# A two-layer decoder on one core: the shared expert leaves the dispatch and stands wholly beside the combination

## The chip, the cores and the metric

The kernel runs on one core of one Trainium2 chip, as one program. The metric is the time of one execution in microseconds (us) on the device; lower is better. TensorE multiplies matrices (PE in the profile; PEld is its weight load), VectorE is DVE, ScalarE is ACT, GpSimd is POOL, and SyncE (SP) issues most of the DMAs.

## The reference, cut to what matters

The program is a decoder of two layers over x of 16 batches x 128 rows x 512 columns. Each layer is self-attention, cross-attention and a mixture of experts (MoE), and after each of the three there is `x = layernorm(x + part(x))`. The change lies in the first layer's MoE alone:

```python
# T = 2048 tokens, D = 512, E = 32 experts, I = 256, K = 4, capacity C = ceil(1.25 * T / E) = 80
topk_idx, topk_w = _router(x, router_w, e_bias)      # 4 experts for each token
# each expert takes its first 80 tokens; what is past its capacity is dropped
Xp = x[slots_token].reshape(E, C, d)
Y = einsum(silu(Xp @ W_gate) * (Xp @ W_up), W_down)
out = zeros((T, d)).at[slots_token].add(Y.reshape(EC, d) * slots_w[:, None])
shared = silu(x @ shared_gate.T) * (x @ shared_up.T) @ shared_down.T     # every token
return out + shared
# and around it: x = layernorm(x + that)
```

The shared expert needs nothing from the router, from the dispatch or from the experts: only x. The combination needs all three.

## The kernel before, in words

The kernel is written by hand in stages. Each stage is a block in which every engine has its own instruction stream, ordered by semaphores. At the end of a block all engines meet in a barrier, so a stage lasts as long as its slowest engine. A semaphore starts with a lead (`head_start`), so that a wait on a step that lies before the first one, such as `done(-1)`, passes at once.

In the first layer's MoE the order of the stages is:

1. `logits_only` ("c"): the router's logits. SP also loads the weights of the first 8 of the 32 experts.
2. `route` ("cr"): VectorE works out weights and target rows for the four choices of each token.
3. `dispatch` ("cd"): GpSimd issues 64 indirect DMAs (16 batches x 4 choices, L1605), each scattering the 128 rows of a batch of `xall` into `packed`. Rows out of bounds are skipped. Then it waits until all have landed. Beside it, in the same block, the shared expert is computed for batches 0 to 7 (`half(0)`).
4. `capped_experts` ("m"): 32 experts of 80 rows each: gate, up and down products, results to `result`. SP loads the remaining experts' weights into a ring of 8.
5. `combine` ("cc"): for each batch GpSimd gathers four sets of 128 rows of `result` (L2094, 64 indirect DMAs in all, four batches in flight). VectorE multiplies and adds them onto `base` (four L2123), takes the statistics (L2127, L2130), GpSimd works out 1/sqrt (L2100, L2102), VectorE normalizes (L2135) and SP stores. Beside it the shared expert is computed for batches 8 to 15 (`half(8)`).

`SharedExpert` writes `base = xall + shared(xall)` for `COUNT = 8` batches from `first` on. For batch k TensorE transposes x (`turn_x`, 4 transposes, L1380), makes the gate product (`up`, 32 matmuls, L1387, into bank pG), then the down product of the batch before (`down`, 8 records, L1395, into pO), then the up product (32 matmuls, L1387, into pU). ScalarE takes silu out of pG into `gate` (L1357) and copies the transposed x out of pX (L1360). VectorE multiplies `h = gate * pU` (L1365, `hidden`) and adds pO and x into `base` (L1370, `add`). There is one buffer for each of `gate` and `h`, and two for the transposed x. Each use loads the shared expert's three weights of 1 MB again.

In the combination VectorE's order is written out by hand: at every second batch b it does `hidden` of shared batch b/2 and `add` of the one before; then `tile(b)` (the four multiply-adds and the statistics) and `normed(b - 1)`. TensorE has one order for both uses.

The next stage, the second layer's self-attention ("d"), begins with SP's load of `d_xin` (L777). The second layer's MoE ("fr", "fd", "n", "fc") uses the same `dispatch` and `combine` with no shared expert; there `dispatch` issues 32 indirect DMAs and nothing runs beside it.

Of the kernel before, what the change touches and what calls it, by code (L numbers as in the profile page):

```python
# [16 lines left out]
P = 128  # L17
D = 512
C = D // P
B = 16  # L20
# [5 lines left out]
def done(n):  # L26

    return n + 1 + LEAD
# [7 lines left out]
class Stage:  # L39
# [3 lines left out]
    def __init__(self, nc, ctx, name):  # L43
        self.nc, self.ctx, self.name, self.used = nc, ctx, name, []
        ctx.callback(self.clear)
# [17 lines left out]
def head_start(engine, *sems):  # L63
    for s in sems:
        engine.sem_inc(s, LEAD)
# [1260 lines left out]
class SharedExpert:  # L1326
# [2 lines left out]

    COUNT = 8

    def __init__(self, nc, st, psum, ident, xall, w_dram, base, first):
        self.nc, self.ident, self.xall, self.w_dram, self.base, self.first = nc, ident, xall, w_dram, base, first
        self.pX, self.pG, self.pU, self.pO = psum[0:4]
        self.wg, self.wu, self.wd = (st.sbuf(n, [P, C, D]) for n in ("wg", "wu", "wd"))
        self.xT = st.sbuf("sxT", [P, 2, C, P])
        self.gate = st.sbuf("gate", [P, C, P])
        self.h = st.sbuf("h", [P, C, P])  # L1340
        self.wg_in, self.wu_in, self.wd_in, self.pe_x, self.pe_g, self.pe_u, self.pe_o = st.sems(
            "wg_in", "wu_in", "wd_in", "pe_x", "pe_g", "pe_u", "pe_o")
        self.act_x, self.act_g, self.v_h, self.v_b = st.sems("act_x", "act_g", "v_h", "v_b")
# [6 lines left out]
    def scalar(self, act):  # L1350
        nc = self.nc
        head_start(act, self.act_x, self.act_g)
        for k in range(-1, self.COUNT):
            if k >= 0:
                act.wait_ge(self.pe_g, done(k))
                act.wait_ge(self.v_h, done(k - 1))
                nc.scalar.activation(self.gate[:], self.pG[:, :], ACT.Silu).then_inc(self.act_g, 1)  # L1357
            if k < self.COUNT - 1:
                act.wait_ge(self.pe_x, done(k + 1))
                nc.scalar.copy(self.xT[:, (k + 1) % 2], self.pX[:, :]).then_inc(self.act_x, 1)  # L1360
# [7 lines left out]
    def add(self, dve, k):  # L1368
        dve.wait_ge(self.pe_o, done(k))
        self.nc.vector.tensor_tensor(self.base[:, self.first + k, :], self.pO[:, :], self.xall[:, self.first + k, :],  # L1370
                                     ALU.add).then_inc(self.v_b, 1)

    def tensor(self, pe):
        nc = self.nc
        head_start(pe, self.pe_x, self.pe_g, self.pe_u, self.pe_o)

        def turn_x(k):
            pe.wait_ge(self.act_x, done(k - 1))
            for c in range(C):
                step = nc.tensor.transpose(self.pX[:, P * c:P * c + P], self.xall[:, self.first + k, P * c:P * c + P],  # L1380
                                           self.ident[:])
            step.then_inc(self.pe_x, 1)

        def up(ps, w, k, sem):
            for i in range(C):
                for c in range(C):
                    step = nc.tensor.matmul(ps[:, P * i:P * i + P], w[:, c, P * i:P * i + P], self.xT[:, k % 2, c, :],  # L1387
                                            start=c == 0, stop=c == C - 1)
            step.then_inc(sem, 1)

        def down(k):
            pe.wait_ge(self.v_h, done(k))
            pe.wait_ge(self.v_b, done(k - 1))
            for c in range(C):
                step = nc.tensor.matmul(self.pO[:, :], self.h[:, c, :], self.wd[:, c, :], start=c == 0, stop=c == C - 1)  # L1395
            step.then_inc(self.pe_o, 1)

        turn_x(0)
        pe.wait_ge(self.wg_in, 16)
        for k in range(self.COUNT):  # L1400
            pe.wait_ge(self.act_x, done(k))
            if k < self.COUNT - 1:
                turn_x(k + 1)
            pe.wait_ge(self.act_g, done(k - 1))
            up(self.pG, self.wg, k, self.pe_g)
            if k == 1:
                pe.wait_ge(self.wd_in, 16)
            if k:
                down(k - 1)
            else:  # L1410
                pe.wait_ge(self.wu_in, 16)
            pe.wait_ge(self.v_h, done(k - 1))
            up(self.pU, self.wu, k, self.pe_u)
        down(self.COUNT - 1)


# [163 lines left out]
            nc.tensor.matmul(pTot[:, 0:B * NE], ones[:], flat(sel), start=True, stop=True).then_inc(pe_c, 1)  # L1580


def dispatch(nc, name, xall, rows, packed, K, bound, ready, shared=None):

    with ExitStack() as ctx:
        st = Stage(nc, ctx, name)
        sent = st.sem("sent")
        if shared:  # L1590
            part = shared(st)
        block = ctx.enter_context(nc.Block())

        if shared:
            @block.sync
            def _(sp):
                part.load(sp)

        @block.gpsimd
        def _(pool):  # L1600
            for s, value in ready:
                pool.wait_ge(s, value)
            for b in range(B):
                for k in range(K):
                    nc.gpsimd.indirect_dma_start(packed, bass.IndirectOffsetOnAxis(ap=rows[:, b, k:k + 1], axis=0),  # L1605
                                                 xall[:, b, :], None, bounds_check=bound, oob_is_err=False).then_inc(sent, 16)
            pool.wait_ge(sent, 16 * K * B)

        if shared:
            @block.scalar  # L1610
            def _(act):
                part.scalar(act)

            @block.vector
            def _(dve):
                head_start(dve, part.v_h, part.v_b)
                for k in range(part.COUNT):
                    part.hidden(dve, k)
                    if k:
                        part.add(dve, k - 1)  # L1620
                part.add(dve, part.COUNT - 1)

            @block.tensor
            def _(pe):
                part.tensor(pe)


class CappedWeights:
# [404 lines left out]
def combine(nc, name, base, result, rows, weight, x_dst, K, shared=None):  # L2033
# [4 lines left out]
    with ExitStack() as ctx:  # L2038
# [16 lines left out]
        if shared:  # L2055
            @block.scalar
            def _(act):
                part.scalar(act)

            @block.tensor  # L2060
            def _(pe):
                part.tensor(pe)

        @block.sync
# [47 lines left out]
        def _(dve):  # L2112
# [19 lines left out]
            def normed(i, n):  # L2132
                dve.wait_ge(g_rs, done(R * i + n))
                dve.wait_ge(y_out[n], landed(i))
                nc.vector.tensor_scalar(yn[:, n], acc[:, n], mv[:, n, 0:1], rstd[:, n:n + 1], ALU.subtract, ALU.mult).then_inc(v_yn, 1)  # L2135

            if shared:
                head_start(dve, part.v_h, part.v_b)
                for b in range(B):
                    k = b // 2  # L2140
                    if b % 2 == 0:
                        part.hidden(dve, k)
                        if k:
                            part.add(dve, k - 1)
                    if b == B - 1:
                        part.add(dve, k)
                    if b >= part.first:
                        dve.wait_ge(part.v_b, done(b - part.first))
                    tile(b // R, b % R)
                    if b:  # L2150
                        normed((b - 1) // R, (b - 1) % R)
                normed(B // R - 1, R - 1)
                return

# [99 lines left out]
def decoder(nc, x, ctxT, c, out):  # L2254
# [12 lines left out]
    with ExitStack() as ctx:  # L2267
# [29 lines left out]
        with ExitStack() as moe:  # L2297
            sc = Stage(nc, moe, "moe1")
            xall = sc.sbuf("xall", [P, B, D])
            narrow_attention(nc, "b", banks, ident, lambda b: x1[b], None, {**of("b_"), "ctxT": ctxT}, 32,  # L2300
                             PLAN_8, rope=True, keep=xall)
            base, logits = sc.sbuf("base", [P, B, D]), sc.sbuf("logits", [P, B, 32])
            weight, rows = sc.sbuf("weight", [P, B, 4]), sc.sbuf("rows", [P, B, 4], U32)
            w = of("c_")

            def half(first):
                return lambda st: SharedExpert(nc, st, psum, ident, xall, w, base, first)

            with ExitStack() as routed:
                weights = CappedWeights(Stage(nc, routed, "cw"), w)  # L2310
                logits_only(nc, "c", psum, ident, xall, w, logits, 32, weights.load_first)
                route(nc, "cr", psum, tri, ones, logits, w, 32, 4, weight, rows, None, True)
                dispatch(nc, "cd", xall, rows, packed1, 4, 32 * 80 - 1, zeroed_rows, half(0))
                capped_experts(nc, psum, ident, packed1.rearrange("(e r) d -> e r d", r=80), result1, zero, weights)
            combine(nc, "cc", base, result1, rows, weight, x2, 4, half(8))
        steps = [t.rearrange("l (j n) d -> j l n d", n=8) for t in (x2, x3)]
        narrow_attention(nc, "d", banks, ident, lambda b: steps[0][b], lambda b: steps[1][b], of("d_"), 16, PLAN_4, causal=True)
        with ExitStack() as moe:
# [129 lines left out]
```

## Time and profile before

| what | value |
|---|---|
| median of 3 runs | 3583.39 us (3581.65 to 3592.33) |
| the profiled execution's own time | 3585.87 us |
| its span, first to last instruction | 3584.1 us |
| mean granted TensorE clock | 0.945 |
| PE busy | 3164.6 us (88%) |
| DVE busy | 2127.6 us (59%) |
| POOL busy | 1434.3 us (40%) |
| ACT busy | 1214.2 us (34%) |

The durations below are from the one profiled execution, which is 2.5 us over the median and inside the spread of the runs. The clock is given as a share of 2.4 GHz: 1.00 is 2.4 GHz and 0.50 is 1.2 GHz. A timeline row has start and duration in us, the engine, the line, the operation with output and input, the shape, the number of instructions merged into the row, and in brackets the idle time before it with what ended it. PEq, POOLq and SPq are the engines' sequencers.

### The profile page before, as it was taken

How to read it: one execution, taken by the hardware profiler on the slowest of the kernel's cores; microseconds unless marked ns; L12 is line 12 of the kernel's file. 1: busy time of each engine (PE TensorE's matmuls, PEld its weight loads, DVE VectorE, ACT ScalarE, POOL GpSimd, SP SyncE). 2: the span in 40 equal slices, each digit the busy share in tenths (PEclk: the TensorE clock that was granted, in tenths of full speed). 3: DMA queues.
4: the chain of work that ended last, by engine and by line, in shares of the span. 5: the costliest groups of instructions: out<-in, count | busy, mean ns of one | idle time of the engine just before them, and what ended most of it. 6: DMA issues, size and time to landing. Idle time of an engine off the chain costs nothing. (4 is left out here: it accounts for less than half of the span.)

```text
span 3584.1 us, 58665 instructions
## 1 busy us (share of the span) xinstructions
PE 3164.6 (88%) x20968; PEld 2611.3 (73%) x20968; DVE 2127.6 (59%) x3614; ACT 1214.2 (34%) x2825; POOL 1434.3 (40%) x1457
## 2 busy tenths in 40 slices
PE   6999999999879998499986999599999999459992
PEld 5888878878767776277774777488888888249892
DVE  4666666577557876411165666466666677235556
ACT  2333333333245454101102333244444444124440
POOL 3454444344322221150073222355565566154545
PEclk9999999999989999699998999799999999779996
DMA  4001013021110011408684111410101000066664
GB/s 164 21 19 46 0 29 121 0 65 60 51 66 26 26 29 40 173 20 298 225 215 120 38 41 34 144 33 31 36 22 35 13 21 10 33 219 226 237 226 155
DMA packets 129140, 301.96 MB, mean 84 GB/s; under 512 B 18601, under 2 KB 30633, under 8 KB 126466
## 3 DMA queue, kind: packets, MB, share of 16 engines
q1 hardware_dynamic: 111938, 263.14, 21.9%
q0 software_dynamic: 15360, 36.25, 3.8%
q8 instruction: 69, 1.13, 0.1%
q10 hardware_dynamic: 1728, 1.07, 0.1%
q14 instruction: 45, 0.37, 0.0%
HBM read 236.90 MB, written 77.60 MB: 88 GB/s over the span
## 5 line engine op out<-in xcount | busy, mean ns | idle before, releaser
L377 POOL TENSOR_TENSOR a_sq<-a_tq,a_sinq 128x256 f32<-128x256 f32 x128 | 150.0, 1192 | 358.6 <-DVE a_tq L448 358.6
L377 POOL TENSOR_TENSOR a_sk<-a_tk,a_sink 128x256 f32<-128x256 f32 x128 | 123.8, 987 | 90.0 <-DVE a_tk L448 90.0
L1605 POOL DMA_INDIRECT packed<-moe_xall,moe_rows x96 | 93.7, 976 | 158.2 <-issue 108.3
L390 POOL TENSOR_TENSOR e_sk<-e_tk 128x512 f32<-128x512 f32 x64 | 66.6, 1040 | 210.0 <-DVE e_tk L475 210.0
L343 ACT COPY a_probT<-bank 128x512 f32<-128x512 f32 x64 | 37.5, 587 | 328.3 <-PE bank L653 328.3
L950 POOL TENSOR_TENSOR d_prob<-d_prob,d_nmax 128x1024 f32<-128x1024 f32 x32 | 63.9, 1998 | 197.7 <-DVE d_nmax L1043 197.7
L335 ACT ACTIVATE e_prob<-bank,e_nb,e_rq 128x128 f32<-128x128 f32 x256 | 113.9, 456 | 82.5 <-DVE e_nb L540 82.5
L330 ACT ACTIVATE a_sm<-a_sm,a_nmax 128x128 f32<-128x128 f32 x256 | 99.8, 391 | 121.6 <-DVE a_nmax L535 121.6
L1907 POOL TENSOR_TENSOR n_wu_lo<-n_wu,n_wu_hi 128x1408 fp32r<-128x1408 f32 x24 | 77.2, 3219 | 124.4 <-DVE n_wu_hi L1948 124.4
L470 DVE TENSOR_TENSOR a_kr<-a_kr,a_sk 128x512 f32<-128x512 f32 x64 | 66.5, 1040 | 88.9 <-POOL a_sk L377 88.9
L81 PE MATMUL bank<-a_wq_hi,a_x_lo 128*128 128x512 f32 x256 | 107.7, 421 | 8.2 <-DVE a_wq_lo L211 8.2
L81 PE MATMUL bank<-e_wo_hi,e_z_lo 128*128 128x512 f32 x256 | 108.3, 423 | 2.9 <-DVE e_z_lo L503 2.9
L81 PE MATMUL bank<-a_wo_hi,a_z_lo 128*128 128x512 f32 x256 | 105.9, 414 | 2.9 <-DVE a_z_lo L503 2.9
L1912 POOL TENSOR_TENSOR n_wd_lo<-n_wd,n_wd_hi 128x1024 fp32r<-128x1024 f32 (+1 forms) x48 | 88.6, 1865 | 49.1 <-ACT n_wd_hi L1880 49.1
L365 POOL TENSOR_TENSOR a_x_lo<-a_xall,a_x_hi 128x512 fp32r<-128x512 f32 x64 | 89.7, 1402 | 41.9 <-ACT a_x_hi L302 41.9
L392 POOL TENSOR_TENSOR e_sq<-e_tq 128x512 f32<-128x512 f32 x64 | 66.6, 1041 | 96.2 <-DVE e_tq L479 96.2
L81 PE MATMUL bank<-a_wk_hi,a_x_lo 128*128 128x512 f32 x256 | 100.7, 393 | 4.4 <-DVE a_wk_lo L211 4.3
L81 PE MATMUL bank<-e_wq_hi,e_x_lo 128*128 128x512 f32 x256 | 102.0, 398 | 1.6 <-DVE e_wq_lo L211 1.6
L83 PE MATMUL bank<-e_wo_hi,e_z_hi 128*128 128x512 f32 x256 | 102.7, 401 | 0.0
L343 ACT COPY e_probT<-bank 128x512 f32<-128x512 f32 x64 | 37.6, 587 | 192.0 <-PE bank L653 192.0
L81 PE MATMUL bank<-a_wv_hi,a_x_lo 128*128 128x512 f32 x256 | 100.0, 391 | 2.2 <-POOL a_wv_lo L211 2.2
L83 PE MATMUL bank<-a_wq_hi,a_x_hi 128*128 128x512 f32 x256 | 101.7, 397 | 0.0
(500 smaller groups left out, 10558.0 us busy)
## 6 DMA issues: line engine op xcount, KB each, us to landing
n_wg<-in_f_wg SPq DMA_DIRECT2D x24, 704.0 KB, 4.5
n_wu<-in_f_wu SPq DMA_DIRECT2D x24, 704.0 KB, 5.9
cw_wg<-in_c_wg SPq DMA_DIRECT2D x32, 512.0 KB, 5.0
cw_wu<-in_c_wu SPq DMA_DIRECT2D x32, 512.0 KB, 6.0
cw_wd<-in_c_wd SPq DMA_DIRECT2D x32, 512.0 KB, 8.1
packed<-all_zero SPq DMA_DIRECT2D x32, 384.0 KB, 4.2
n_xe<-packed SPq DMA_DIRECT2D x48, 256.0 KB, 2.7
n_wd<-in_f_wd SPq DMA_DIRECT2D x24, 512.0 KB, 6.6
```

Of the source, the lines that this page charges most:

```text
L81: nc.tensor.matmul(ps, a_lo, b_hi, start=start, stop=False)
L83: return nc.tensor.matmul(ps, a_hi, b_hi, start=False, stop=stop)
L330: step = nc.scalar.activation(prob[:, j, :], sm[:, j, :], ACT.Exp, bias=nmax[:, j:j + 1], accum_out=rsum[:, j:j + 1])
L335: step = nc.scalar.activation(prob[:, j, :], pS[:, P * j:P * j + P], ACT.Exp, bias=nb[:, j:j + 1], scale=rq[:, par, j:j + 1], accum_out=rs ...
L343: nc.scalar.copy(probT[:], pP[:, :]).then_inc(act_pt, 1)
L365: sub = nc.gpsimd.tensor_tensor(x_lo[:, par].rearrange("p c t -> p (c t)"), xall[:, b, :], x_hi[:, par].rearrange("p c t -> p (c t)").bitc ...
L377: step = nc.gpsimd.tensor_tensor(o, i, s, ALU.mult)
L390: nc.gpsimd.tensor_tensor(sk[:], tk[:], tk[:], ALU.mult).then_inc(g_k, 1)
L392: nc.gpsimd.tensor_tensor(sq[:], tq[:], tq[:], ALU.mult).then_inc(g_q, 1)
L1605: nc.gpsimd.indirect_dma_start(packed, bass.IndirectOffsetOnAxis(ap=rows[:, b, k:k + 1], axis=0), xall[:, b, :], None, bounds_check=bound, ...
L1907: nc.gpsimd.tensor_tensor(lo["u"][:, w], raw["u"][:, w], hi["u"][:, w].bitcast(F32), ALU.subtract).then_inc(g_u, 1)
L1912: sub = nc.gpsimd.tensor_tensor(o, x, y.bitcast(F32), ALU.subtract)
```

## The change

The dispatch of the first layer's MoE has no shared expert beside it any more. The combination has all 16 batches of it. To that end:

- `SharedExpert` takes the number of batches (`count`), and the one instance has `first = 0` and 16.
- `h` is no buffer of its own: it is `gate`, written in place by `hidden`. ScalarE's silu of batch k therefore waits until the down product of batch k-1 is done (`pe_o`), where before it waited for VectorE's multiplication (`v_h`).
- TensorE's first steps (`turn_x` of batches 0 and 1, the gate and the up product of batch 0) move into `begin`, called in the same block right ahead of `tensor`, with the same order.
- VectorE's order in the combination becomes: for k from 0 to 16, `hidden(k)`, `add(k - 1)`, and then the tiles up to b = k - 1, each followed by `normed(b - 1)`. With `first = 0` and 16 batches that is one tile for each k from 1 on.
- One of the two loads of the three shared weights is gone.

```diff
-    COUNT = 8
-    def __init__(self, nc, st, psum, ident, xall, w_dram, base, first):
+    def __init__(self, nc, st, psum, ident, xall, w_dram, base, first, count):
+        self.COUNT = count
...
-        self.h = st.sbuf("h", [P, C, P])
+        self.h = self.gate
...
-                act.wait_ge(self.v_h, done(k - 1))
+                act.wait_ge(self.pe_o, done(k - 1))
                 nc.scalar.activation(self.gate[:], self.pG[:, :], ACT.Silu).then_inc(self.act_g, 1)
...
+    def begin(self, pe):
+        head_start(pe, self.pe_x, self.pe_g, self.pe_u, self.pe_o)
+        self.turn_x(pe, 0)
+        pe.wait_ge(self.wg_in, 16)
+        pe.wait_ge(self.act_x, done(0))
+        self.turn_x(pe, 1)
+        self.up(pe, self.pG, self.wg, 0, self.pe_g)
+        pe.wait_ge(self.wu_in, 16)
+        self.up(pe, self.pU, self.wu, 0, self.pe_u)
...
-        for k in range(self.COUNT):
+        for k in range(1, self.COUNT):
...
-def dispatch(nc, name, xall, rows, packed, K, bound, ready, shared=None):
+def dispatch(nc, name, xall, rows, packed, K, bound, ready):
...
-        if shared:
-            @block.sync
-            def _(sp):
-                part.load(sp)
...
             if shared:
                 head_start(dve, part.v_h, part.v_b)
-                for b in range(B):
-                    k = b // 2
-                    if b % 2 == 0:
+                b = 0
+                for k in range(part.COUNT + 1):
+                    if k < part.COUNT:
                         part.hidden(dve, k)
-                        if k:
-                            part.add(dve, k - 1)
-                    if b == B - 1:
-                        part.add(dve, k)
-                    if b >= part.first:
-                        dve.wait_ge(part.v_b, done(b - part.first))
-                    tile(b // R, b % R)
-                    if b:
-                        normed((b - 1) // R, (b - 1) % R)
+                    if k:
+                        part.add(dve, k - 1)
+                    until = min(part.first + k, (k + 1) * B // part.COUNT, B)
+                    while b < until:
+                        if b >= part.first:
+                            dve.wait_ge(part.v_b, done(b - part.first))
+                        tile(b // R, b % R)
+                        if b:
+                            normed((b - 1) // R, (b - 1) % R)
+                        b += 1
                 normed(B // R - 1, R - 1)
                 return
...
-                dispatch(nc, "cd", xall, rows, packed1, 4, 32 * 80 - 1, zeroed_rows, half(0))
+                dispatch(nc, "cd", xall, rows, packed1, 4, 32 * 80 - 1, zeroed_rows)
                 capped_experts(nc, psum, ident, packed1.rearrange("(e r) d -> e r d", r=80), result1, zero, weights)
-            combine(nc, "cc", base, result1, rows, weight, x2, 4, half(8))
+            combine(nc, "cc", base, result1, rows, weight, x2, 4, whole)
```

## Rows read from the trace of the kernel before

**Rows 1.** Busy time by stage: dispatch, experts, combination; window, PE, PEld, DVE, ACT, POOL, clock, DMA.
```profile
1502.00:1600.00 98.00, 91.79 (x608) 75.60 (x608) 10.29 (x16) 9.98 (x17) 62.49 (x64) 0.95 0.18 60
1600.00:1795.00 195.00, 187.05 (x1280) 149.41 (x1280) 26.14 (x65) 28.36 (x64) 0.09 (x2) 0.96 0.73 248
1795.00:1912.00 117.00, 93.98 (x608) 76.27 (x608) 79.82 (x144) 8.70 (x16) 83.77 (x98) 0.91 0.83 207
```

**Rows 2.** SP's waits from 1500 to 1612 us: what ended each, total, times, longest.
```profile
SPq L1587 <- PEq L1587: 96.7, 1, 96.7
```

**Rows 3.** Timeline of the dispatch: first and last scatter, its end, the experts' first load.
```profile
1503.10 1.22 POOL L1605 DMA_INDIRECT packed<-moe_xall,moe_rows  x1 [79.63 <-issue]
...
1583.82 0.97 POOL L1605 DMA_INDIRECT packed<-moe_xall,moe_rows  x1 [0.30 <-issue]
...
1594.28 0.69 DVE L1365 TENSOR_TENSOR cd_h<-cd_gate,bank 128x512 f32<-128x512 f32 x1 [9.29 <-PE bank L1387]
...
1595.71 3.67 PE L1395 MATMUL bank<-cd_wd,cd_h 128*128 128x512 f32 x8 [1.54 <-DVE moe_base L1370]
...
1599.42 0.69 DVE L1370 TENSOR_TENSOR moe_base<-bank,moe_xall 128x512 f32<-128x512 f32 x1 [3.86 <-PE bank L1395]
1600.97 3.84 SPq L1671 DMA_DIRECT2D m_xe<-packed  x8
```

**Rows 4.** Timeline of the second layer's dispatch: first and last scatter of 32, next load.
```profile
3121.05 1.11 POOL L1605 DMA_INDIRECT packed<-moe_xall,moe_rows  x1 [49.90 <-PEq L1587]
...
3160.78 0.97 POOL L1605 DMA_INDIRECT packed<-moe_xall,moe_rows  x1 [0.30 <-issue]
3167.24 0.33 SPq L1819 DMA_DIRECT2D n_xe<-packed  x1
```

**Rows 5.** All 96 scatters (L1605): time from issue to landing.
```profile
DMA to landing us min/median/max: 2.1/2.4/9.2
```

**Rows 6.** Timeline of PE and VectorE in the combination's first batches.
```profile
1807.20 3.74 PE L1387 MATMUL bank<-cc_sxT,cc_wu 128*128 128x128 f32 x32
...
1811.21 3.74 PE L1387 MATMUL bank<-cc_sxT,cc_wg 128*128 128x128 f32 x32
...
1822.06 0.69 DVE L1365 TENSOR_TENSOR cc_h<-cc_gate,bank 128x512 f32<-128x512 f32 x1 [1.75 <-PE bank L1387]
...
1822.23 3.74 PE L1387 MATMUL bank<-cc_sxT,cc_wg 128*128 128x128 f32 x32
...
1825.80 3.60 PE L1395 MATMUL bank<-cc_wd,cc_h 128*128 128x512 f32 x8
1826.00 0.60 ACT L1357 ACTIVATE cc_gate<-bank 128x512 f32<-128x512 f32 x1 [9.94 <-PE bank L1387]
...
1827.24 0.68 DVE L2135 TENSOR_SCALAR cc_yn<-cc_acc,cc_mv,cc_rstd 128x512 f32<-128x512 f32 x1
```

**Rows 7.** Timeline of the dispatch: gate products of shared batches 6 and 7.
```profile
1572.85 3.74 PE L1387 MATMUL bank<-cd_sxT,cd_wg 128*128 128x128 f32 x32
...
1583.42 3.74 PE L1387 MATMUL bank<-cd_sxT,cd_wg 128*128 128x128 f32 x32
```

**Rows 8.** Timeline of the combination's end and the next stage's first load.
```profile
1903.53 0.69 DVE L1370 TENSOR_TENSOR moe_base<-bank,moe_xall 128x512 f32<-128x512 f32 x1 [1.09 <-PE bank L1395]
1904.53 0.75 DVE L2123 SCALAR_TENSOR_TENSOR cc_acc<-cc_got,moe_weight,moe_base 128x512 f32<-128x512 f32 x1 [0.31 <-DMA cc_got<-result,moe_rows]
...
1915.92 0.63 SPq L777 DMA_DIRECT2D d_xin<-x  x1
```

**Rows 9.** Busy time and clock at the start of the experts and of the combination.
```profile
1603.00:1607.00 4.00, 3.43 (x20) 3.15 (x21) 0.98 (x2) 0.00 (x0) 0.00 (x0) 0.71 0.90 241
1607.00:1611.00 4.00, 4.00 (x21) 4.00 (x21) 0.00 (x0) 0.30 (x1) 0.00 (x0) 0.50 0.08 20
...
1615.00:1620.00 5.00, 5.00 (x21) 4.21 (x21) 0.32 (x1) 0.30 (x1) 0.00 (x0) 0.50 0.00 0
...
1801.00:1807.00 6.00, 6.00 (x34) 6.00 (x34) 0.00 (x0) 0.00 (x0) 4.58 (x5) 0.58 1.02 401
```

More of the change, by code:

```diff
@@ L1371, in add, with turn_x, up @@
                                      ALU.add).then_inc(self.v_b, 1)
+    def turn_x(self, pe, k):
+        pe.wait_ge(self.act_x, done(k - 1))
+        for c in range(C):
+            step = self.nc.tensor.transpose(self.pX[:, P * c:P * c + P], self.xall[:, self.first + k, P * c:P * c + P],
+                                            self.ident[:])
+        step.then_inc(self.pe_x, 1)
+    def up(self, pe, ps, w, k, sem):
+        for i in range(C):
+            for c in range(C):
+                step = self.nc.tensor.matmul(ps[:, P * i:P * i + P], w[:, c, P * i:P * i + P], self.xT[:, k % 2, c, :],
+                                             start=c == 0, stop=c == C - 1)
+        step.then_inc(sem, 1)
+    def begin(self, pe):
[7 more added lines that the diff above has]
+        self.up(pe, self.pU, self.wu, 0, self.pe_u)
     def tensor(self, pe):
         nc = self.nc
[L1375 to L1389, printed above, removed]
         def down(k):
@@ L1396, in down @@
             step.then_inc(self.pe_o, 1)
-        turn_x(0)
-        pe.wait_ge(self.wg_in, 16)
-        for k in range(self.COUNT):
+        for k in range(1, self.COUNT):
             pe.wait_ge(self.act_x, done(k))
             if k < self.COUNT - 1:
-                turn_x(k + 1)
+                self.turn_x(pe, k + 1)
             pe.wait_ge(self.act_g, done(k - 1))
-            up(self.pG, self.wg, k, self.pe_g)
+            self.up(pe, self.pG, self.wg, k, self.pe_g)
             if k == 1:
                 pe.wait_ge(self.wd_in, 16)
-            if k:
-                down(k - 1)
-            else:
-                pe.wait_ge(self.wu_in, 16)
+            down(k - 1)
             pe.wait_ge(self.v_h, done(k - 1))
-            up(self.pU, self.wu, k, self.pe_u)
+            self.up(pe, self.pU, self.wu, k, self.pe_u)
         down(self.COUNT - 1)
@@ L1589, in dispatch @@
         sent = st.sem("sent")
-        if shared:
-            part = shared(st)
         block = ctx.enter_context(nc.Block())
-        if shared:
-            @block.sync
-            def _(sp):
-                part.load(sp)
         @block.gpsimd
@@ L1607, in _ @@
             pool.wait_ge(sent, 16 * K * B)
[L1609 to L1619, printed above, removed]
-                        part.add(dve, k - 1)
[L1621 to L1625, printed above, removed]
 class CappedWeights:
@@ L2061, in _ @@
             def _(pe):
+                part.begin(pe)
                 part.tensor(pe)
@@ L2138, in _ @@
                 head_start(dve, part.v_h, part.v_b)
-                for b in range(B):
-                    k = b // 2
-                    if b % 2 == 0:
+                b = 0
+                for k in range(part.COUNT + 1):
+                    if k < part.COUNT:
                         part.hidden(dve, k)
-                        if k:
-                            part.add(dve, k - 1)
-                    if b == B - 1:
-                        part.add(dve, k)
-                    if b >= part.first:
-                        dve.wait_ge(part.v_b, done(b - part.first))
-                    tile(b // R, b % R)
-                    if b:
-                        normed((b - 1) // R, (b - 1) % R)
+                    if k:
[8 more added lines that the diff above has]
+                        b += 1
                 normed(B // R - 1, R - 1)
@@ L2304, in decoder, with whole @@
             w = of("c_")
-            def half(first):
-                return lambda st: SharedExpert(nc, st, psum, ident, xall, w, base, first)
+            def whole(st):
+                return SharedExpert(nc, st, psum, ident, xall, w, base, 0, B)
             with ExitStack() as routed:
```

## Prediction

> **What bounds the kernel now.** I read the whole kernel first and then only its first MoE, because stages are cut off by barriers and the change touches two of them. The table of busy time by stage [rows 1] is to be read against the length of each stage. In the dispatch TensorE is busy for 91.8 of 98 us and GpSimd for 62.5; in the combination TensorE is busy for 94.0 of 117, GpSimd for 83.8 and VectorE for 79.8; between them lie the experts, where TensorE is busy for 187 of 195. So TensorE is close to full in all three, and its work in the dispatch (608 matmul records) and in the combination (608 again) is the same eight shared batches.
>
> The waits of SP say who ends the dispatch: SP reached the closing barrier at once and stood there 96.7 us, released by TensorE's sequencer [rows 2]. The timeline shows it: the last scatter is issued at 1583.82, but the last down product ends at 1595.71 + 3.67 = 1599.38, VectorE's last addition at 1600.11, and the experts' first load goes out at 1600.97 [rows 3]. The dispatch is thus bound by the shared expert, by a small margin over GpSimd's 64 issues: (1583.82 - 1503.10) / 63 = 1.281 us each.
>
> In the combination GpSimd, VectorE and TensorE all have about 80 to 94 us of work in 117, so each hides behind the others.
>
> **The dispatch.** What goes: eight shared batches of TensorE, 16 VectorE operations (all of its 10.3 us there), 17 of ScalarE's, and three loads of 1 MB. What stays is 64 issues and the landing. Does an issue get cheaper alone? The second layer's dispatch has no neighbour, and its pace is (3160.78 - 3121.05) / 31 = 1.282 us [rows 4], the same. So the last issue stays at 1583.82. From there to the next stage's first load the second dispatch takes 3167.24 - 3160.78 = 6.46 us [rows 4]; the same here gives 1583.82 + 6.46 = 1590.28. The stage shortens by 1600.97 - 1590.28 = **10.7 us**. Bounds: with the fastest landing, 2.1 us [rows 5], and the 0.86 us that lay between VectorE's last addition and the load [rows 3], 1586.8, or 14.2 us saved; with the slowest landing, 9.2 us, in place of the 2.4 of the median, 1590.28 + 6.8 = 1597.1, or 3.9 us saved. I take the second dispatch's row, since it is the same code with the same end.
>
> The skill has a rule that would give more. First the row: 16 VectorE operations lie between the scatters of the first dispatch and none between those of the second, and the pace is 1.281 against 1.282 us [rows 3, 4]. The Trainium skill, page "SBUF — State Buffer", section "SBUF: two separate sides", says that while VectorE runs an operation that takes the port pair it shares with GpSimd, GpSimd can't write the descriptors of the DMAs it issues. By that rule the issues would get quicker by up to VectorE's 10.3 us, and the sum below would be 56.9 in place of 67.2.
>
> **The experts.** Nothing of their code changes. TensorE had worked until 1599.38, was idle for less than the 4 us to 1603.4, and still fell to 0.50, 1.2 GHz, within its first matmuls (0.71 on average from 1603 to 1607) and stayed there, busy all the time, until 1620 at least: some 15 us [rows 9]. Now it will have rested for more than 85 us. It starts at the low level then, where it was from 1607 on anyhow, so I cost this at 0. Bounds: in the combination the low stretch of busy work was over by 1807 [rows 9], some 6 us; if the experts warmed as fast, some 9 us less at half speed would save 5 us. The other way, the full clock that they still had for part of 1603 to 1607 goes: up to 2 us.
>
> **The combination: the PE stream.** A shared batch costs TensorE a transpose, a gate product of 3.74, a down product of 3.60 and an up product of 3.74 us. Start to start of the gate product it is 1822.23 - 1811.21 = 11.02 us [rows 6]; the last batch has no transpose ahead of it and takes 1583.42 - 1572.85 = 10.57 us [rows 7]. `begin` has the same instructions and waits in the same order as before, in the same block, so batch 0's up product ends where it did, at 1807.20 + 3.74 = 1810.94. Then 14 x 11.02 + 10.57 = 164.85 us follow, and the last up product ends at T = 1975.79.
>
> Can the others keep that pace? VectorE's round of `hidden`, `add`, one `tile` and one `normed` ran from 1822.06 to 1827.24 + 0.68 = 1827.92, 5.86 us [rows 6]: it is idle for nearly half of 11.02. GpSimd was busy for 83.8 us over 16 batches in the combination [rows 1], 5.2 us a batch, and with 0.30 us between issues (as between the rows of the dispatch) 6.4 us at most. Neither waits for the other within a round. The old order asked for two tiles a round: `hidden` and `add` are about 1.4 us of the 5.86, a tile with its `normed` 4.5, so 10.3 us of 11.02 with no room for a late gather. Its TensorE stream alone would have reached the last `add` at 1810.94 + 6 x 11.02 + 10.57 + 0.1 + 5.10 = 1892.8 (the last two terms are derived below), and it started at 1903.53 [rows 8]: 10.7 us were lost to VectorE's order. One tile a round doesn't lose them.
>
> **The combination: the alias.** `h` in the place of `gate` makes silu of batch k wait for the down product of k-1. TensorE goes on into the up product of 3.74 us meanwhile. Silu takes 0.60 us and starts with the end of the product that releases it (1826.00, against the gate's 1822.23 + 3.74 = 1825.97) [rows 6]; the copy of x behind it is as long (ScalarE's 17 operations in the dispatch were busy for 9.98 us, 0.59 each [rows 1]). Both are over about 1.3 us after the down product's end, 2.4 us ahead of the up product's, where `hidden` and the next transpose need them. Cost 0. If this cover were gone, the price would be those 1.3 us in each of 15 rounds, 20 us. A gain isn't possible, since the wait only comes later than the one it replaces. The wait stands on ScalarE, and behind it only the copy of x, which TensorE's next round asks for.
>
> **The combination: its tail.** `hidden(15)` starts about 0.1 us after T. VectorE then has `add(14)`, tile 14 and `normed(13)` ahead of `add(15)`: 5.86 us. The down product of 15 is done 1599.38 - 1594.28 = 5.10 us after `hidden` [rows 3], so VectorE, not TensorE, sets this. From the start of the last `add` to the next stage's first load it took 1915.92 - 1903.53 = 12.39 us, with 0.31 in it for a gather that will long have landed [rows 8]: 12.1. The next stage begins at 1975.79 + 0.1 + 5.86 + 12.1 = 1993.85, on the old scale, against 1915.92: **77.9 us later**. Bounds: a tail between 2 us less and 3 us more; a low stretch at its start as long as the experts' [rows 9] would cost (15 - 6) / 2 = 4.5 us.
>
> **The sum.** +77.9 - 10.7 + 0 + 0 = +67.2 us. Nothing else is changed: the following stage starts after TensorE has been idle for over 12 us either way. The profiled execution's own 3585.87 would become 3653.1. It is 2.5 us above the median of the runs, so for the median I forecast 3583.4 + 67.2 = **3650.6 us**. In plain words: the old dispatch hid 82 us of GpSimd behind eight batches; the new one hides nothing, and the eight batches come back whole at 8 x 11.02 = 88.2 us, less the 10.7 us that the old combination lost to VectorE's order, with 0.4 us of difference in the tails (88.2 - 10.7 + 0.4 = 77.9).
>
> **Rivals.**
> - *The forecast*: TensorE sets the combination. 3650.6 us, 3645 to 3657 with its own bounds. Chance 0.76.
> - *The experts warm up at once after the rest*. For it speaks that the other start [rows 9] took 6 us; against it, that the experts' instructions are the same ones, for which it took some 15. 3650.6 - 5 = 3645.6, down to 3642 with the fast landing (3.5 us more). Chance 0.10.
> - *The alias or VectorE's order holds TensorE up*, round for round. For it speaks that VectorE's order did so before; against it stand the 2.4 us of slack of ScalarE and the 5.2 us of VectorE. 3650.6 + 20 = 3670.6; a smaller stall of 0.5 us a round gives 3658.1. Chance 0.09.
> - *The port rule holds*: the scatters speed up by VectorE's 10.3 us, 3640.3 us. The two equal paces speak against it. Chance 0.02. (The Trainium skill's page "SBUF — State Buffer" states this rule in the section named above.)
> - *Not slower*: the scatter alone is far quicker. Its place is the issue at L1605. The point from which it decides: the 67.2 us must come out of 64 issues, 1.05 us each, so the pace would have to fall from 1.281 to 0.23 us, below the 0.97 us that each issue is busy. At exactly that pace 3583.4; at 0.2 us 3581.5. Only that the second dispatch has other row numbers leaves it open. Chance 0.02, and 0.01 for what ends within the uncertainty.
>
> That the change doesn't do what it says is not open: the diff takes the blocks out.
>
> **How the numbers follow.** The range reaches from the second rival to a small stall: 3641 to 3660; it leaves out the heavy stall (about 0.05), the port rule and the fast scatter. About 0.3% (11 us) is what a measurement of this kernel can tell from no change. All cases but the last are 57 us or more above the time before, five times that: slower 0.97, same 0.01, faster 0.02.
>
> **What would show it.** In the profile after: the dispatch has no PE rows, SP's wait at its barrier is released by GpSimd's sequencer and shorter by about 11 us; scatter pace 1.28; the first expert load about 6.5 us after the last issue; the low clock at the experts' start until the first down products. In the combination 1216 matmul records, gate products 11.02 us apart with no wait of TensorE for VectorE but one near the end, silu released by the down product, VectorE busy at about 0.5, POOL too; 195 us from the block's first load to the next stage's. It would be wrong if the rounds stand further apart than 11.02 (the alias), if the combination's length is below 180 us, or if the scatter's pace moves.

## The result and the profile after

The changed kernel takes 3654.97 us (median of 8 runs, 3646.45 to 3658.88), the kernel before 3584.43 us beside it. The ratio is 1.0193, with a 95% interval from 1.0181 to 1.0205: slower by 65 to 73 us. The forecast was 3650.6, or a ratio of 1.0188, inside that interval. The profiled execution has a span of 3651.0 us against 3584.1, 66.9 more; the sum had asked for 67.2. The stages below show that several terms were off by 1 to 2 us each and offset one another.

The busy time by stage comes first, of the kernel after; the columns are those of [rows 1].

```profile
1500.00:1590.00 90.00, 0.00 (x0) 0.00 (x0) 0.00 (x0) 0.00 (x0) 62.49 (x64) 0.50 0.10 30
1590.00:1784.00 194.00, 188.33 (x1280) 150.51 (x1280) 26.03 (x64) 29.64 (x65) 0.00 (x0) 0.94 0.73 249
1784.00:1980.00 196.00, 178.79 (x1216) 147.30 (x1216) 89.92 (x160) 17.28 (x32) 76.87 (x98) 0.96 0.46 124
```

TensorE does nothing in the dispatch; all 1216 records stand in the combination, where it is busy for 179 of 196 us. GpSimd's 64 scatters cost 62.49 us with neighbours and without, to the hundredth. The stages can be cut at four events: the first scatter, the experts' first load (`m_xe`), the combination's first load (`cc_wg`), and the next stage's (`d_xin`).

| from one event to the next, us | before | after | difference | forecast |
|---|---|---|---|---|
| start of the span to the first scatter | 1503.1 | 1501.5 | -1.6 | 0 |
| dispatch, to `m_xe` | 97.9 | 89.1 | -8.8 | -10.7 |
| experts, to `cc_wg` | 193.8 | 194.9 | +1.2 | 0 |
| combination, to `d_xin` | 121.2 | 197.7 | +76.5 | +77.9 |
| the rest | 1668.2 | 1667.8 | -0.4 | 0 |
| span | 3584.1 | 3651.0 | +66.9 | +67.2 |

The timeline of the dispatch after answers to [rows 3]:

```profile
1501.48 1.22 POOL L1601 DMA_INDIRECT packed<-moe_xall,moe_rows  x1 [79.89 <-PEq L1590]
...
1582.21 0.97 POOL L1601 DMA_INDIRECT packed<-moe_xall,moe_rows  x1 [0.31 <-issue]
1590.58 3.84 SPq L1649 DMA_DIRECT2D m_xe<-packed  x8
```

The pace is (1582.21 - 1501.48) / 63 = 1.281 us, unchanged, but from the last issue to the next load 8.37 us pass, not the 6.46 of [rows 4]. SP's wait at the barrier, which answers to [rows 2]:

```profile
SPq L1590 <- PEq L1590: 89.4, 1, 89.4
```

The profile names TensorE's sequencer as the releaser again, although TensorE had no work in this block. The name in [rows 2] was therefore no evidence that TensorE ended the old dispatch; only the timeline of [rows 3] shows that.

The timeline of the combination's rounds after, with batch 0's up product (`cc_wu`) first, against [rows 6]:

```profile
1796.74 3.74 PE L1382 MATMUL bank<-cc_sxT,cc_wu 128*128 128x128 f32 x32
...
1811.77 3.74 PE L1382 MATMUL bank<-cc_sxT,cc_wg 128*128 128x128 f32 x32
1822.78 3.74 PE L1382 MATMUL bank<-cc_sxT,cc_wg 128*128 128x128 f32 x32
```

```profile
1819.04 0.60 ACT L1356 ACTIVATE cc_gate<-bank 128x512 f32<-128x512 f32 x1 [9.94 <-PE bank L1403]
1819.53 0.58 ACT L1359 COPY cc_sxT<-bank 128x512 f32<-128x512 f32 x1
...
1822.24 0.47 PEld L1375 LDWEIGHTS bank<-all_ident,moe_xall 128*128 128x128 f32 x4
```

A round is 11.01 us. ScalarE is released by the down product (L1403), as the alias asks, and its copy is over at 1820.11, 2.1 us before TensorE turns the next x. The end, against [rows 8]:

```profile
1961.56 3.73 PE L1382 MATMUL bank<-cc_sxT,cc_wu 128*128 128x128 f32 x32
...
1965.39 0.69 DVE L1364 TENSOR_TENSOR cc_gate<-cc_gate,bank 128x512 f32<-128x512 f32 x1 [4.75 <-PE bank L1382]
...
1966.83 3.67 PE L1403 MATMUL bank<-cc_wd,cc_gate 128*128 128x512 f32 x8 [1.54 <-DVE moe_base L1369]
...
1971.14 0.68 DVE L1369 TENSOR_TENSOR moe_base<-bank,moe_xall 128x512 f32<-128x512 f32 x1
...
1983.24 0.63 SPq L777 DMA_DIRECT2D d_xin<-x  x1
```

From batch 0's up product to the last one, end to end, 1965.29 - 1800.48 = 164.81 us pass. From there to the next stage's load it is 17.95 us; the forecast was 0.1 + 5.86 + 12.1 = 18.06. The waits in the new combination show what stands behind what:

```profile
ACT cc_gate L1356 <- PE bank L1403: 148.8, 15, 10.0
DVE cc_gate L1364 <- PE bank L1382: 105.1, 16, 22.2
POOL cc_rstd L2079 <- DVE cc_mv L2109: 94.7, 16, 10.7
...
PE bank L1403 <- DVE moe_base L1369: 1.5, 1, 1.5
```

ScalarE, VectorE and through it GpSimd all wait for TensorE in every round; TensorE waits for VectorE once, 1.5 us, near the end.

### The profile page after: what moved, and what is told of

It reads as the page before. It is cut to its first block and busy times, and to the rows that moved or that the text cites. A ratio compares the mean times of both kernels' runs of the same rounds, so it can differ in the third digit from the quotient of the medians.

```text
span 3651.0 us, 58652 instructions
## 1 busy us (share of the span) xinstructions
PE 3157.8 (86%) x20968; PEld 2606.7 (71%) x20968; DVE 2127.2 (58%) x3614; ACT 1214.1 (33%) x2825; POOL 1427.6 (39%) x1457
## 5 line engine op out<-in xcount | busy, mean ns | idle before, releaser
L377 POOL TENSOR_TENSOR a_sk<-a_tk,a_sink 128x256 f32<-128x256 f32 x128 | 123.8, 986 | 90.0 <-DVE a_tk L448 90.0
L1724 PE MATMUL bank<-all_ident,m_xe 80*128 80x80 f32 x128 | 15.3, 246 | 109.9 <-DMA m_xe<-packed 109.9
L1724 PEld LDWEIGHTS bank<-all_ident,m_xe 80*128 80x128 f32 x128 | 14.4, 152 | 128.7 <-DMA m_xe<-packed 111.5
```

The source lines that it names most:

```text
L377: step = nc.gpsimd.tensor_tensor(o, i, s, ALU.mult)
```

## The experiments

Each was timed beside its own runs of the kernel before, and each ratio is to those; lengths of stages are from each one's profiled execution, cut at the same events as above.

**A buffer of its own for h** (undoes the alias alone):

```diff
-        self.h = self.gate
+        self.h = st.sbuf("h", [P, C, P])
...
-                act.wait_ge(self.pe_o, done(k - 1))
+                act.wait_ge(self.v_h, done(k - 1))
```

> The changed kernel, with a buffer of its own for h and silu waiting for VectorE's multiplication again. Theory (the alias is hidden behind the up product of 3.74 us): gate products stay 11.02 us apart, the combination stays 197.7 us from its first load to the next stage's, the time stays within 0.3% of 3655 us. Rival (the alias holds TensorE up, 1.3 us a round): 20 us faster, 3635 us.

Measured: 3650.37 us, 1.0173 (1.0150 to 1.0196). The combination takes 197.3 us against 197.7. The gate products of two rounds are 11.02 us apart:

```profile
1812.37 3.74 PE L1382 MATMUL bank<-cc_sxT,cc_wg 128*128 128x128 f32 x32
...
1823.39 3.74 PE L1382 MATMUL bank<-cc_sxT,cc_wg 128*128 128x128 f32 x32
```

The alias costs nothing that shows, and its rival at 20 us is refuted. The interval of the ratio overlaps that of the changed kernel (1.0181 to 1.0205), so the times alone don't tell the two kernels apart.

**The dispatch alone changed** (the kernel before without the first half):

```diff
-                dispatch(nc, "cd", xall, rows, packed1, 4, 32 * 80 - 1, zeroed_rows, half(0))
+                dispatch(nc, "cd", xall, rows, packed1, 4, 32 * 80 - 1, zeroed_rows)
...
-                    prev = acc[:, n] if k else base[:, b]
+                    prev = acc[:, n] if k else (base[:, b] if not shared or b >= part.first else part.xall[:, b])
```

> The kernel before, whose dispatch has no shared expert beside it; the combination has batches 8 to 15 as before. Left out of the computation: the shared expert of batches 0 to 7. Theory (stages add up, the dispatch is set by GpSimd's 64 issues at 1.28 us and the landing): first scatter to the experts' first load 89.1 us as in the changed kernel, against 97.9 before, the combination unchanged at 121 us, together 9 us less, 3575 us. Rival (the 1.9 us that the landing took longer in the changed kernel than forecast is chance): 87.2 us, 3573 us. Rival (the work of the shared expert costs nothing in the dispatch because something else ends it): no change, 3584 us.

Half of the shared expert (batches 0 to 7) is left out of the result. Measured: 3585.04 us, 0.9986 (0.9974 to 0.9998), 1 to 9 us less. The dispatch is 89.2 us, so the 8.4 us after the last issue are no chance. But the combination took 126.4 us, not 121, with the same work in it, and the experts 194.9 us, not 193.8; the first scatter came 2.3 us later as well. In this profile these three took back the whole gain: its span is 3584.1 us, as before. The waits of its combination, in us, times and longest, show more time lost to gathers than before, where the second row was 0.5 us:

```profile
PE bank L1395 <- DVE moe_base L1370: 11.5, 3, 7.2
...
DVE cc_acc L2123 <- DMA cc_got<-result,moe_rows: 6.9, 3, 2.7
```

One profile can't tell whether the longer combination comes from the change or from a spread of that stage.

**Half the gathers, in the kernel before:**

```diff
+    KG = 2
-                for k in range(K):
+                for k in range(KG):
...
-                dve.wait_ge(g_in[n], 16 * K * (i + 1))
+                dve.wait_ge(g_in[n], 16 * KG * (i + 1))
...
-                    ins = nc.vector.scalar_tensor_tensor(out=acc[:, n], in0=got[:, n, k, :], ...
+                    ins = nc.vector.scalar_tensor_tensor(out=acc[:, n], in0=got[:, n, k % KG, :], ...
```

> The kernel before, where the first layer's combination gathers two of each token's four sets and uses each twice. Left out of the computation: the third and fourth expert's rows. VectorE's and TensorE's work and order are the same; GpSimd has 32 issues less, about 41 us. Theory A, as the prediction had it (VectorE's order of two tiles a round holds TensorE up): the combination stays at 121 us. Theory B (GpSimd's queue of gathers sets the pace of the old combination, VectorE waits for it, TensorE for VectorE): the combination falls to what TensorE's stream asks for, 10 to 11 us less, 3574 us.

The third and fourth expert's rows are left out of the result. Measured: 3571.64 us, 0.9947 (0.9930 to 0.9964). The combination falls to 108.0 us, with VectorE's order of two tiles a round untouched. Theory A, the prediction's, falls: the order alone is not what held TensorE up. The gathers are needed for it. The path shows in what VectorE waited for GpSimd in the combination of the kernel before (in all, times, longest):

```profile
DVE cc_yn L2135 <- POOL cc_rstd L2102: 12.4, 10, 2.0
```

VectorE seldom waited for a gather itself (0.5 us). It waited for the 1/sqrt that GpSimd works out behind four issues of gathers in its own queue. With half the gathers this wait is 0.7 us, once, and it is the same in the changed kernel.

**The same in the changed kernel** (the same edit):

> The changed kernel, with half of the first layer's gathers, each used twice. Left out of the computation: the third and fourth expert's rows. Theory (TensorE's stream sets the new combination): GpSimd's 41 us less change nothing, the combination stays at 197.7 us, 3655 us. Rival (the gathers set the pace there too, as in the old combination): the combination falls by 10 us or more, 3645 us or less.

The same rows are left out. Measured: 3643.81 us, 1.0173 (1.0155 to 1.0190), from 2 runs. That time is the rival's (3645 us or less), but the stage is the theory's: the combination takes 194.8 us, 2.9 less. The span is 7.4 us less than the changed kernel's, and 3.6 of these lie ahead of the first scatter, where nothing was changed. Its parts, by its timeline:

```profile
1781.86 0.36 SPq L1345 DMA_DIRECT2D cc_wg<-in_c_sg  x1
...
1792.58 3.74 PE L1382 MATMUL bank<-cc_sxT,cc_wu 128*128 128x128 f32 x32
...
1957.39 3.73 PE L1382 MATMUL bank<-cc_sxT,cc_wu 128*128 128x128 f32 x32
...
1976.63 0.63 SPq L777 DMA_DIRECT2D d_xin<-x  x1
```

From the first up product's end (1796.32) to the last one's (1961.12) it is 164.80 us. The forecast for the full kernel was 164.85, and there it was 1965.29 - 1800.48 = 164.81. TensorE's stream doesn't notice the gathers; the 3 us come from the start (0.5) and from the tail after the last up product (15.5 against 17.95). The rival had asked for 10 us of the stage. The same cut in gathers is worth 13 us in one combination and 3 in the other.

**Four batches beside the dispatch, twelve beside the combination**, and **seven and nine**. `COUNT` becomes a parameter and VectorE's order is the changed kernel's; `h` keeps its own buffer:

```diff
-                dispatch(nc, "cd", xall, rows, packed1, 4, 32 * 80 - 1, zeroed_rows, half(0))
+                dispatch(nc, "cd", xall, rows, packed1, 4, 32 * 80 - 1, zeroed_rows, some(0, 7))
...
-            combine(nc, "cc", base, result1, rows, weight, x2, 4, half(8))
+            combine(nc, "cc", base, result1, rows, weight, x2, 4, some(7, 9))
```

> The kernel before with four shared batches beside the dispatch and twelve beside the combination. Theory: dispatch 89.1 us as with none beside it; combination by TensorE's stream 16.2 + 10 x 11.02 + 10.57 + 18.05 = 155.0 us, 34 more than before; together 25 us over the time before, 3610 us. Rival (a batch moved costs less than its 11 us beyond nine, since part of the stream still hides behind the gathers): combination 145 us or less, 3600 us.

> The kernel before with seven shared batches beside the dispatch and nine beside the combination, in VectorE's order of the changed kernel. Theory (each stage lasts as long as the longest of its streams): dispatch TensorE 97.9 - 11.0 = 86.9 us, less than GpSimd's 89.1, so 8.8 us less; combination TensorE 16.2 + 7 x 11.02 + 10.57 + 18.05 = 122.0 against 121.2, so 1 us more; in all 8 us less than before, 3576 us. Rival (a batch moved costs its whole 11 us in the combination since GpSimd or VectorE is the bound there already): 8.8 less and 11 more, 3587 us.

> Seven shared batches beside the dispatch, nine beside the combination, a second time on the chip with more rounds. Expected from the first time: dispatch 89.1 us, combination 125 to 128 us, ratio to the kernel before 0.9976, between 0.9965 and 0.9987.

Measured: with twelve, 3602.72 us, 1.0058 (1.0041 to 1.0075), from 2 runs, dispatch 89.2, combination 153.1. With nine, 3580.44 us, 0.9976 (0.9965 to 0.9987), dispatch 89.2, combination 127.2; and again 3575.28 us, 0.9981 (0.9973 to 0.9990), 89.3 and 124.9. So seven and nine, with nothing left out, is 0.2% faster than the kernel before. Its combination missed the 122.0 us asked of TensorE by 3 to 5. TensorE's rounds were not the reason: after the start all gate products stand 11.01 to 11.02 us apart, the last one 10.58. The end is: from the last up product to the next stage's load 25.1 and 22.7 us pass, against 17.95 in the changed kernel. In both the last gather is issued just after the last up product's end (1889.17 against 1888.86 in the first), and in the first VectorE stands before a late gather ahead of its last `hidden`:

```profile
1889.09 0.81 DVE L2123 SCALAR_TENSOR_TENSOR cc_acc<-cc_got,moe_weight,moe_base 128x512 f32<-128x512 f32 x1 [3.28 <-DMA cc_got<-result,moe_rows]
```

So at nine batches the gathers are as long as TensorE's stream. From twelve batches to sixteen the combination grows by (197.7 - 153.1) / 4 = 11.2 us a batch, the whole price; from eight (121.2) to nine by 4 to 6.

**GpSimd's queue made lighter**, with eight and eight, and with seven and nine:

```diff
             def norm(b):
                 n = b % R
-                pool.wait_ge(v_mv, done(b))
-                nc.gpsimd.tensor_tensor(rstd[:, n:n + 1], mv[:, n, 1:2], eps[:], ALU.add).then_inc(g_ve, 1)
                 pool.wait_ge(g_ve, done(b))
...
-                norm(b)
                 if b + R < B:
                     gather(b + R)
+                norm(b)
...
+                dve.wait_ge(v_mv, done(b))
+                nc.vector.tensor_scalar(rstd[:, n:n + 1], mv[:, n, 1:2], EPS, None, ALU.add).then_inc(g_ve, 1)
```

> Eight batches beside each stage as before, with GpSimd's work in the combination made lighter: VectorE adds eps, and GpSimd issues the next gathers ahead of its one remaining step (the power -0.5) for the batch. Theory (the old combination is set by GpSimd's queue): 16 operations of 0.2 to 0.8 us and their hand-over go, 6 to 8 us, and the combination takes 113 to 115 us, 3577 us. Rival (VectorE's order of two tiles a round is the bound): it stays at 121 or gets longer by VectorE's 16 small operations, 3 us.

> The same lighter GpSimd work with seven batches beside the dispatch and nine beside the combination. Theory: dispatch 89.1 us, 8.8 less; combination now by TensorE, 122 us or less, against 127.2 measured for the same split before; in all 3571 to 3576 us, the fastest of the kernels. Rival (TensorE's stream and tail bind already and the 127.2 came from the clock falling at the end): 127 us again, 3580 us.

Both have VectorE's order of the changed kernel, as the splits above have it. Measured: eight and eight 3583.52 us, 0.9998 (0.9988 to 1.0008), combination 122.1, where 113 to 115 was expected; seven and nine 3577.13 us, 0.9990 (0.9979 to 1.0000), combination 123.8, where 122 or less was. The queue did get shorter: with eight and eight the last gather is issued 94.8 us after the stage's first load, 99.5 before. But the median time from issue to landing rose from 7.3 to 9.4 us, and the stage kept its length. In the middle of that combination, in a window as in [rows 1], the DMA engines are busy for 0.96 of the time:

```profile
1849.00:1869.00 20.00, 18.64 (x123) 14.85 (x122) 17.00 (x33) 1.07 (x2) 16.37 (x16) 1.00 0.96 187
```

and in the kernel before for 0.86:

```profile
1850.00:1870.00 20.00, 19.86 (x146) 17.07 (x145) 14.39 (x26) 1.07 (x2) 16.40 (x19) 1.00 0.86 189
```

That a shorter queue of GpSimd runs into the transfers fits these rows, but this run doesn't show it, since the edit does two more things. It puts the 1/sqrt behind four issues of the next gathers, and VectorE waited 12.3 us for it, as long as before (12.4). And it gives VectorE 16 operations more, 82.1 us of work in place of 79.8.

**Half the width of each gather, in the kernel before:**

```diff
-        got = st.sbuf("got", [P, R, K, D])
+        got = st.sbuf("got", [P, R, K, D // 2])
+        narrow = result.rearrange("r (h d) -> (r h) d", h=2)
...
-                    nc.gpsimd.indirect_dma_start(got[:, n, k, :], None, result,
+                    nc.gpsimd.indirect_dma_start(got[:, n, k, :], None, narrow,
...
-                    ... in0=got[:, n, k, :], ...
+                    ... in0=got[:, n, j:j + 2, :].rearrange("p a d -> p (a d)"), ...      # j = k // 2 * 2
```

> The kernel before, where each of the 64 gathers of the first layer's combination (and of the second's 32) fetches rows of 256 columns in place of 512, and VectorE uses two of them as one full row. Left out of the computation: half of every gathered row; the rows are not the right ones. GpSimd's 64 issues and VectorE's and TensorE's work stay, the bytes are halved. Theory B (GpSimd's queue of issues sets the old combination): it stays at 121 us, 3584 us. Theory C (the transfers themselves, with the DMA engines 0.8 busy, set it): it falls to about the 108 us of the run with half the gathers, 3571 us. Both in part: between the two.

Half of each gathered row is left out, and the rows are not the right ones. Measured: 3586.20 us, 1.0002 (0.9992 to 1.0012), combination 123.3. The stage does not care for bytes. But this doesn't tell issues from transfers: the DMA queue's row (packets, MB, share of the 16 engines' time) is in this run, from 1795 to 1915,

```profile
q0 software_dynamic: 3072, 8.39, 61.8%
```

and in the kernel before, over its combination,

```profile
q0 software_dynamic: 5120, 16.78, 64.3%
```

Half the bytes kept the engines busy for nearly as long. With half the gathers it was 30.2%. What counts is the number of gathers, of 128 rows each, and it sets both GpSimd's issues and the transfers' time. Which of the two bounds the old combination stays open.

## Why the prediction was right, point by point

- **The combination, +77.9: it measured +76.5.** The rounds (11.02, measured 11.01), the stream of 164.85 (164.81) and the tail of 18.06 (17.95) held. What is left is the start: from the first load to the end of batch 0's up product 14.95 us against 16.19 before. The clock rose earlier, with a mean of 0.73 from 1791 to 1797, against 0.58 from 1801 to 1807 before [rows 9]. The prediction had taken the start as unchanged, with a bound for a longer low stretch only.
- **The alias, 0: held**, by the experiment and by 2.1 us of slack on the timeline, where 2.4 were forecast.
- **The dispatch, -10.7: it measured -8.8**, inside its bounds (-3.9 to -14.2). The term that was mis-sized is the end of the stage after the last issue, taken as 6.46 us from the second layer's dispatch; it is 8.37. All eight kernels with seven, four or no batches in the dispatch lie at 89.1 to 89.3 us there, so it is a property of the stage. The second layer's dispatch takes 6.47 us again in the changed kernel. The landings don't make the difference: in the changed kernel the slowest took 2.9 us, and the DMA engines moved nothing after 1584. What fills the 6 us from there to the load isn't shown by any run.
- **The experts, 0: +1.2.** The term's upper bound of 2 us was for the full clock that they had for part of 1603 to 1607. It is gone: TensorE was at 0.50 from its first matmul at 1593.1 to 1613, where before, in a stage that began 10.4 us later, it had 0.92 from 1603 to 1605 and was back at 1.00 from 1622. The same eight kernels have 194.7 to 195.3 us here, the four with the old dispatch 193.7 to 193.9. The rival of a quicker warm-up is refuted:

```profile
1593.00:1597.00 4.00, 3.90 (x20) 3.62 (x20) 0.98 (x2) 0.00 (x0) 0.00 (x0) 0.50 0.93 232
...
1605.00:1610.00 5.00, 5.00 (x21) 4.28 (x21) 0.32 (x1) 0.30 (x1) 0.00 (x0) 0.50 0.00 0
1610.00:1613.00 3.00, 3.00 (x9) 1.31 (x7) 0.05 (x1) 0.49 (x1) 0.00 (x0) 0.50 0.00 0
```

- **The scatter's pace: held**, 1.281 us. This refutes, for the dispatch, the rival by which VectorE's 10.3 us had slowed the scatters, and the only case in which the kernel wasn't slower. VectorE's operations there each read one input from PSUM, and are of another kind than those beside which GpSimd's issues do stretch (last section).
- **The 10.7 us that the old combination lost: the size was right, the cause wrong.** The step "10.7 us were lost to VectorE's order", with "One tile a round doesn't lose them" behind it, failed as an explanation. With half the gathers the old order lost nothing (108.0 us against the 16.19 + 6 x 11.02 + 10.57 + 18.06 = 110.9 that TensorE's stream asks for). The old stage was paced by the gathers: GpSimd had no wait of any size but its own issue gaps (17.8 us) until the last gather, and a mean of 0.8 of the DMA engines' time was in use. The last up product shows that only half of the 10.7 us was TensorE held up:

```profile
1888.98 3.73 PE L1387 MATMUL bank<-cc_sxT,cc_wu 128*128 128x128 f32 x32
```

  It ends at 1892.71, 5.1 us behind the 1887.63 of a stream with no stall; the tail from there to 1915.92, 23.2 us, is 5.1 us longer than 18.06. The sum survived since sixteen batches are longer than the gathers whatever delayed eight. Where the two are about as long, at nine batches, the same reasoning missed by 3 to 5 us.
- **"195 us from the block's first load to the next stage's"** doesn't follow from the prediction's own terms: 16.19 + 164.85 + 18.06 = 199.1 us. Measured were 197.7. VectorE was busy for 0.45 of it, GpSimd for 0.39, where about 0.5 was forecast for both.
- **The reading of [rows 2]** as "released by TensorE's sequencer" was no evidence, as the result section shows; the forecast that the wait would be released by GpSimd's sequencer was wrong in the name. The wait got shorter by 7.3 us (96.7 to 89.4), not by about 11.

Of the 66.9 us in the spans no more than 0.4 lie behind the combination, and 1.6 us came off before the first changed stage, where the two programs have the same work. That the sum came out within 0.3 us is luck in part: the dispatch gave 1.9 us less than forecast and the experts cost 1.2 more, while the combination cost 1.4 less and 1.6 and 0.4 us fell away in stages without a change.

## What to carry to other kernels

Work that fills another engine's wait costs little only up to the length of that wait. Eight batches beside 89 us of scatters cost 8.8 us together. Eight more beside the combination cost 76.5 us there: 9.6 each on average, 4 to 6 for the first, and 11.2 once TensorE's stream alone sets the stage. Balance such a split by comparing the streams stage by stage, and at the crossing point allow for some us more than the longest stream: at nine batches it was 3 to 5. When several engines are busy for two thirds to four fifths of a stage, halve one stream's work on the chip before naming the bound; the order in the code misled the prediction here, and the wait table pointed at GpSimd's queue but could not tell its issues from its transfers.

## What the runs showed of the hardware that was not expected

- A gather of 128 rows costs the DMA engines nearly the same with 1 KB rows as with 2 KB rows: 61.8% against 64.3% of the 16 engines' time, with 8.39 against 16.78 MB.
- GpSimd's issues of gathers stretch beside some of VectorE's operations, and its scatters in the dispatch don't. Each group is engine, operation, count, busy us, mean ns, then idle time. The old combination:

```profile
L2094 POOL DMA_INDIRECT cc_got<-result,moe_rows x64 | 68.6, 1072 | 18.9 <-issue 17.8 <-DVEq L65 1.1
```

The new one:

```profile
L2073 POOL DMA_INDIRECT cc_got<-result,moe_rows x64 | 61.5, 960 | 18.5 <-issue 17.8 <-POOL cc_eps L2066 0.7
```

In the old combination 22 of the 64 issues took 1.04 to 1.44 us, and each of them ran beside one of VectorE's multiply-adds (L2123), as the second and third POOL row do here:

```profile
1884.97 0.96 POOL L2094 DMA_INDIRECT cc_got<-result,moe_rows  x1 [0.31 <-issue]
...
1886.02 2.33 DVE L2123 SCALAR_TENSOR_TENSOR cc_acc<-cc_got,moe_weight,cc_acc 128x512 f32<-128x512 f32 x3
1886.23 1.37 POOL L2094 DMA_INDIRECT cc_got<-result,moe_rows  x1 [0.30 <-issue]
1887.90 1.27 POOL L2094 DMA_INDIRECT cc_got<-result,moe_rows  x1 [0.30 <-issue]
```

The other 42 took 0.94 to 1.00 us, 15 of them beside a multiply-add too, so it doesn't stretch every issue. In the new combination all 64 took 0.94 to 1.00 us, and none ran beside one: they fall into VectorE's wait for TensorE. With twelve batches beside the combination six issues of 1.08 us ran beside the normalization (L2135) and no multiply-add. The dispatch's 64 scatters have a mean of 976 ns both beside the shared expert and alone. VectorE's operations there read one input from PSUM, while the multiply-adds read two from SBUF. The Trainium skill, page "SBUF — State Buffer", section "SBUF: two separate sides", names the VectorE operations that take the port pair it shares with GpSimd: those in one of its two-port modes, and those with two SBUF inputs, the latter only against a GpSimd operation that reads SBUF. The stages agree with that distinction, and by an estimate from the two groups it cost the old combination 68.6 - 61.5 = 7.1 us of GpSimd's time. No run varied the operands alone.
- The experts' matmuls stayed at 0.50 (1.2 GHz) from 1593.1 until 1613 under continuous work, after more than 100 us without any. Before, after less than 4 us without work, they were at 0.50 from 1605 to 1620 at least, and at 1.00 from 1622.
